# Second attention: the turned inputs leave VectorE in unit 3 instead of 5, and are read back ahead of the keys' transfers

### Which function is being tuned?

```python
x = x + attn_a(layernorm(x))
x = x + ffn(layernorm(x))
# third step, on layernorm(x):
q = rope((x @ wq.T).reshape(b, s, 16, 8).transpose(0, 2, 1, 3))
k, v = rope(x @ wk), x @ wv                       # one shared head of 8
scores = einsum('bhqd,bkd->bhqk', q, k) / sqrt(8)
w = softmax(where(causal, -inf, scores), axis=-1)
x = x + einsum('bhqk,bkd->bhqd', w, v).transpose(0, 2, 1, 3).reshape(b, s, d) @ wo.T
x = x + ffn(layernorm(x))
```

### What does the change do?

In the second attention VectorE turns the input of job n+2 in unit 3, ahead of adding the attention output to the residual, where it did so at the end of unit 5. SyncE issues the read of the turned blocks right behind their write, ahead of the keys' transfers, where it did so behind them. The kernel's first attention keeps its order, except that the read made in its last job, job 7, also moves ahead of the keys.

```diff
@@ sync: stack(n), second attention
                 stack_terms(sp, QM, n, 0)
                 stack_terms(sp, QM, n, 1)
                 write_turned(n - 1)
+                read_turned(n - 1)
 
                 sp.wait_ge(parts_done[KP], n + 1)
...
@@ sync: loop over jobs
                 if n + 1 < JOBS:
                     stack(n + 1)
-                    read_turned(n)
+                    if kind_of(n + 1) == "A":
+                        read_turned(n)
...
@@ vector: job_b(n)
                     if u == 3:
+                        if pre:
+                            turn_pre(n)
                         add_attention(n)
                     if u == 4:
                         ln_variance("post", n)
-                    if u == 5 and pre:
-                        turn_pre(n)
                     if u == 6 and nxt:
                         place_v(n)
```

### What does the profiler show before the change?

The page is one execution under the profiler, slowest core; times in us unless marked ns, Lnnn a source line. Parts: engine busy times, 40 slices in busy tenths (PEclk is TensorE's granted clock), DMA queues, the critical chain, the costliest instruction groups (busy, mean ns, idle before and its releaser), DMA issues.

```text
span 530.2 us, 11554 instructions
## 1 busy us (share of the span) xinstructions
PE 483.2 (91%) x4423; PEld 189.1 (36%) x4423; DVE 387.8 (73%) x1072; ACT 422.9 (80%) x488; POOL 315.5 (60%) x365
## 2 busy tenths in 40 slices
PE   9789999989999999899999988998898889889895
PEld 7522233323333233233322333333333333334344
DVE  3557787887768878877787686868686868676676
ACT  3389998989989889898898887878687867767852
POOL 5654565785666747856574476767675757363311
PEclk9899999999999999999999999999899999999999
DMA  6832032230231312403301111121212121210000
GB/s 254 251 115 74 30 125 46 81 108 14 101 100 52 123 26 85 117 1 120 80 34 39 21 62 32 61 52 62 51 61 52 61 52 61 53 42 22 11 21 23
DMA packets 62778, 36.81 MB, mean 69 GB/s; under 512 B 33120, under 2 KB 59904, under 8 KB 62592
## 3 DMA queue, kind: packets, MB, share of 16 engines
q1 hardware_dynamic: 61328, 34.98, 21.7%
q10 hardware_dynamic: 1392, 1.05, 0.6%
HBM read 9.40 MB, written 5.64 MB: 28 GB/s over the span
## 4 chain that ended last, share of the span: by engine, by line
PE 46%; DVE 15%; POOL 10%; ACT 10%; SPq 7%; DMA 7%; issue 4%; ACTq 1%; DVEq 0%; POOLq 0%
PE o_bank L1012 18%; ACT probs L806 9%; POOL post_normed L545 5%; PE scores L952 4%; PE scores L955 4%; DMA pre_xt<-turned_dram 4%; PE aux_bank L896 3%; PE aux_bank L917 3%; DVE scores L1127 3%; SPq L611 2%; SPq L617 2%; SPq L586 2%; DMA keys_dram<-key_parts 2%; PE aux_bank L925 2%; PE aux_bank L922 2%
## 5 line engine op out<-in xcount | busy, mean ns | idle before, releaser
L806 ACT ACTIVATE probs<-scores 128x1024 f32<-128x1024 f32 (+1 forms) x448 | 404.6, 967 | 83.5 <-DVE scores L1127 67.1
L1127 DVE TENSOR_TENSOR scores<-scores,pack_fold 128x256 f32<-128x256 f32 x256 | 106.2, 426 | 54.9 <-PE scores L955 52.8
L1012 PE MATMUL o_bank<-probs,v_heads 128*32 128x512 f32 x1024 | 136.4, 604 | 4.3 <-DVE o_blocks L1214 4.3
L1012 PE MATMUL o_bank<-probs,v_shared 128*32 128x512 f32 (+3 forms) x1024 | 89.5, 445 | 0.0
L955 PE MATMUL scores<-stack 32*128 32x256 f16 (+3 forms) x512 | 66.4, 298 | 3.2 <-DMA stack<-parts 2.7
L968 PE MATMUL scores<-stack 32*128 32x256 f16 (+3 forms) x512 | 44.9, 305 | 13.4 <-ACT probs L806 12.3
L1127 DVE TENSOR_TENSOR scores<-scores,pack_rest 128x256 f32<-128x256 f32 x128 | 50.5, 422 | 9.0 <-PE scores L968 8.1
L952 PEld LDWEIGHTS scores<-stack 32*128 32x128 f16 x384 | 16.4, 91 | 103.4 <-ACT probs L806 91.4
L689 POOL TENSOR_TENSOR residual<-gated,residual 128x512 f32<-128x512 f32 x15 | 19.3, 1287 | 55.7 <-DVE gated L1266 55.7
L952 PE MATMUL scores<-stack 32*128 32x256 f16 (+2 forms) x384 | 47.8, 278 | 3.1 <-ACT probs L806 2.8
L545 POOL TENSOR_SCALAR pre_normed<-residual,pre_moments,pre_rstd 128x128 f32<-128x128 f32 x60 | 48.1, 812 | 2.6 <-POOL pre_rstd L670 2.5
(11 more groups left out here) (163 smaller groups left out, 661.0 us busy)
## 6 DMA issues: line engine op xcount, KB each, us to landing
stack<-parts SPq DMA_DIRECT2D x154, 128.0 KB, 2.1
turned_dram<-blocks_turned SPq DMA_DIRECT2D x13, 256.0 KB, 2.2
pre_xt<-turned_dram SPq DMA_DIRECT2D x52, 64.0 KB, 2.6
pack_rest<-pack_rest_dram SPq DMA_DIRECT2D x1, 1821.0 KB, 10.1
out_dram<-residual SPq DMA_DIRECT2D x7, 256.0 KB, 2.3
stack<-keys_dram SPq DMA_DIRECT2D x32, 32.0 KB
stack<-parts ACTq DMA_DIRECT2D x6, 128.0 KB, 2.6
pack_fold<-pack_fold_dram SPq DMA_DIRECT2D x1, 576.0 KB, 6.0
```

The source lines that it names most:

```text
L806: act.activation(dst, src, ACT.Exp, scale=scale / (LIFT * LIFT)).then_inc(exp_done, 1)
L1012: last = pe.matmul(o_bank[32 * j:32 * j + 32, q0:S], v, probs[:, g % 4, j, col:col + S - q0], start=first, stop=final and kt == 3)
L1127: dve.tensor_tensor(blocks, blocks, table_ap(table, 2), op).then_inc(diag_done, 1)
```

### How fast was the old version?

| what | before |
|---|---|
| median of three runs | 530.59 us (529.18 to 530.88) |
| the profiled execution, its own time | 531.96 us |
| its span in the trace | 530.2 us |
| busy over the span: TensorE, ScalarE, VectorE, GpSimd | 91%, 80%, 73%, 60% |
| TensorE's mean busy time in a second-attention job | 24.2 of 26.2 to 28.5 us |
| granted clock of the stretches 380.8 to 408.4 and 435.3 to 463.8 us (one job each) | 0.94 |
| granted clock of the other six job stretches from 274.7 to 490 us | 1.00 |
| first scores of job 11 (line 968), start | 376.81 us |
| q for job 12 (line 896), start | 380.76 us |

### What happened to the run time?

The kernel now needs 0.82% more time.

| what | before | after |
|---|---|---|
| median of nine runs each, in turn on one chip | 530.88 us | 534.86 us |
| ratio, 95% interval | | 1.0082 [1.0057, 1.0108] |
| the profiled execution, its own time | 531.96 us | 535.74 us |
| its span | 530.2 us | 533.9 us |
| TensorE's waits for `pre_xt` in the second attention | 4.4 us | none |

What follows compares the result with a forecast made beforehand. It took a loop through SyncE's queue to set when a second-attention job can begin: some 6 us lost to late keys against 4.4 us gained, about 1.7 us more, 532.3 us, range 527 to 536 us.

Steps and rivals of the forecast that it cites:

- The waits for the turned inputs go away: TensorE in the second attention: q should no longer wait for its turned inputs, a wait of 4.4 us in six jobs.
- That 4.4 us are gained by it: TensorE, second attention: with the reads no longer behind the keys, up to 4.4 us gained over six jobs.
- Keys and scores were tied, so that a delay of the keys reaches TensorE: Second attention: first scores start about when the keys land, so any keys delay reaches TensorE despite only 0.9 us waits.
- The earlier turn fits into VectorE's gap and costs almost nothing: VectorE: the turn moves into a 0.66 us gap spent waiting for TensorE, at almost no cost.
- The write takes about 3.4 us to land even when it is issued sooner: SyncE's queue: write leaves only 0.64 us sooner, lands after 3.4 us, so reads run from about 366.95 to 369.6.
- The way to a faster kernel: SyncE's write lands about a microsecond faster, keys undelayed, 4.4 us kept: about 526 us; chance of over 0.3% faster 0.23.
- The keys start about 1.0 us late in each of six jobs, 6 us in all: SyncE's queue: reads ahead of the keys end about 369.6, keys start about 1.0 us late, some 6 us lost.
- The keys are ready when they were before: Keys' transfers on SyncE: the forecast took the keys as ready for 368.59, their time before the change.

### Why was the prediction right, and where its sum was too small?

The prediction was 532.3 us, a little slower, against 534.86 measured. The main cause of the loss is the one it named: SyncE's queue sends in program order, so the four reads of the turned blocks, which must wait for the write to land, now hold back the keys, and TensorE's waits for the keys rose from 0.9 to 8.5 us while 4.4 us of waits for the turned inputs went away.

- **The waits for the turned inputs go away: right. That 4.4 us are gained by it: only in part.** After the change TensorE had no such wait. But from the first scores of a job to the first issue of the next query stacks it took 52.0 us over jobs 9 to 13, where it had been 51.9 us: q came sooner, and the stacks did not. GpSimd makes them right behind `pre_normed`, and in four of these five jobs, in either trace, q was there before that ended: GpSimd went on to it without idle time. Only job 14, which has no `pre_normed`, had its stacks 1.2 us sooner after its first scores (9.04 us, where it had been 10.26).
- **Keys and scores were tied, so that a delay of the keys reaches TensorE: right.** In four jobs the keys' issues came 1.42 to 2.03 us late and TensorE waited 0.15 to 0.21 us less than that; in job 8 a delay of 1.57 us became a wait of 2.29 us. That both sums are 8.5 us is partly chance.
- **The earlier turn fits into VectorE's gap and costs almost nothing: right.** With the turn alone moved the kernel took 530.21 us against 530.87 before, ratio 0.9991 [0.9964, 1.0017]. In the trace after, adding the attention output began 1.31 us after the end of the turn of `o_t` in job 10; before the change it was 1.32 us.
- **The write takes about 3.4 us to land even when it is issued sooner: right.** The median over jobs 8 to 13 was 3.4 us after the change. The way to a faster kernel, a landing a microsecond quicker, came true in job 9 alone, where the write had landed after 2.25 us. It did not decide there: GpSimd had the keys ready 1.5 us later than in the other jobs, so that even a landing of 3.4 us would not have held them up.
- **The keys start about 1.0 us late in each of six jobs, 6 us in all: too small against the moment when they are ready, about right against the old timing.** Against the moment when GpSimd had them ready, five jobs lost 1.4 to 2.0 us and one 0.02 us, 8.5 us in sum. In job 10, where the 1.0 us was worked out, it was 1.64 us. Three small things add up to the difference. The query stacks' issues took 2.77 us, not 2.54. The steps of 0.10 us ahead of the write and 0.10 us ahead of the keys were not counted. And the keys were ready 0.2 us sooner against the stacks (7.38 us after their first issue, where it had been 7.58).
- **The keys are ready when they were before: not so.** This is the step that the sum lacked. Before the change GpSimd waited for VectorE's `post_var_eps` ahead of the norm in five of the six jobs, 4.8 us in all; after it, in job 9 alone, 1.6 us. Counted from the first issue of the query stacks, the keys were ready 2.9 us sooner in sum over the six jobs, but the queue held them back. Counted the same way, they left 5.4 us later in sum than before (54.3 us, where it had been 48.9), 0.2 to 1.5 us in each job.

So the sum can be read in two ways. By TensorE's waits, 8.5 us less 4.4 us and less the 0.9 us of before give 3.2 us net, where the prediction had 1.7. By the path from stacks to stacks, the forecast loss of 6 us came out at 5.4 us, and the forecast gain of 4.4 us fell short, because in jobs 9 to 13 the sooner q showed only in sooner keys, and these stood behind the reads. In the run that read an older block the queue was free, and the keys left 7.4 us after the stacks' first issue in every job. The span grew by 3.7 us and the median by 4.0 us. That the forecast came so near is partly luck: the 0.9 us was not taken off, and job 10 was taken for all six jobs.

The sooner keys go with the sooner q. In the three kernels whose q does not wait for its inputs (the change, the reads ahead with the turn left in unit 5, and the reads ahead of an older block) the keys were ready 7.36 to 7.40 us after the stacks' first issue in all jobs but two, and in those two the granted clock was low (0.59 over the first 8.3 us in the one, 0.88 over the whole job in the other). How much of the 2.9 us is the clock's was not separated: two of the five jobs in which GpSimd waited before the change ran at 0.94.

That the queue's wait is the cause, not the traffic, was shown by a run in which the reads kept their place and size but took the block that the job before had written and that had landed long ago, so that the second attention worked on other inputs: the waits for the keys fell to 0.4 us and the kernel took 524.86 us, 6 us less than before the change (part of that may be a higher granted clock, 0.995 to 0.997). With only the wait for the landing put ahead of the keys, and the reads behind them, it took 530.82 us, ratio 0.9988 [0.9958, 1.0018]. So neither the wait nor the issues alone hold the keys; a wait of 3.4 us and issues of 2.7 us in a row do. With the reads ahead and the turn left in unit 5 the kernel took 537.47 us, the whole loss without the turn.

The Trainium skill, in "DMA: Bandwidth & Descriptors", section "Rules for kernel authors", advises, for overlapping a DMA with compute, to issue it early, compute, and wait on its semaphore late. The run with the older block agrees: there the wait for a write came a whole job after its issue, and the time fell to 524.86 us.

### What carries over to other kernels?

Before a transfer is moved forward in an in-order queue, add up what it brings with it: its own issues and every wait it stands behind, here 3.4 and 2.7 us, and compare the end with the moment when the next transfer of that queue has its data. Do this for every job and not for one, and ask whether the change moves that moment too. A wait that goes away is gained only if nothing else holds the next step: here q came sooner, and the step behind it still stood behind other work of GpSimd. In this kernel a read that depends on a write of the same queue did not delay the keys while it stood behind them, where the write landed in the meantime, and held them up when it stood right behind the write. A wait row of nearly zero (0.9 us for the keys) can be a tie and not slack; see in the timeline how close the data came.

### What did the runs show of the hardware?

The 256 KB write to DRAM mostly took longer to land in the second attention than in the first, in whichever place it was issued. The median over the seven writes of the first attention was 2.0 us in every kernel. Over the six of jobs 8 to 13 it was 3.5 us in the kernel before, 3.4 us in the kernel after, 3.3 us with the read moved alone, 4.0 us with the turn moved alone, 3.7 us with the older block and 3.7 us with the wait alone. What makes it longer there was not tried. By the Trainium skill, "DMA: Bandwidth & Descriptors", section "Anatomy of one DMA", a transfer on GpSimd's path costs about 2.0 us plus its bytes over 436 GB/s, most of the 2 us being the receipt of the write; an estimate from that page for 256 KB is 2.6 us. These writes are issued by SyncE, and here the measured times decide: 2.0 us in the first attention, 2.25 us in job 9 of the kernel after, and 3.3 us or more in its other five jobs.

The kernel with the older block also shows how even the second attention is when hardly any transfer comes late: its keys' issues of jobs 8 to 13 follow each other every 26.07 to 26.08 us, at a granted clock of 1.00 throughout. Before the change the same issues came 26.1 to 28.0 us apart, and two of the jobs ran at 0.94.
